# Stores of the last stage issued by ScalarE instead of SyncE

**Trace summary.** How to read it: one execution, slowest core, us unless ns; L and a number is a source line. 1 busy time by engine, 2 the same in 40 slices (tenths; PEclk the granted TensorE clock), 3 DMA queues, 4 the chain that set the end, 5 groups by cost and what they waited for, 6 DMA issues and landing times.

```text
span 2265.9 us, 34395 instructions
## 1 busy us (share of the span) xinstructions
PE 1780.6 (79%) x10072; PEld 986.1 (44%) x10072; DVE 1359.7 (60%) x3074; ACT 623.1 (27%) x1833; POOL 1341.1 (59%) x1257
## 2 busy tenths in 40 slices
PE   1879999996588887888859999887777777877711
PEld 0745454553366665666644457664111111111110
DVE  7265555556866666666664355442666666666686
ACT  0010000002565555655544433333000000000075
POOL 2067777776477777777741114336777777777600
PEclk9979999998799999999988999998999999999955
DMA  4623333422599999999974443444999999999976
GB/s 153 212 63 89 105 106 87 111 82 103 208 358 364 353 364 353 361 357 356 364 263 130 149 149 122 139 149 148 361 366 357 356 352 361 353 358 357 334 248 210
DMA packets 191505, 555.73 MB, mean 245 GB/s; under 512 B 46530, under 2 KB 49730, under 8 KB 191340
## 3 DMA queue, kind: packets, MB, share of 16 engines
q0 software_dynamic: 136576, 413.57, 50.5%
q1 hardware_dynamic: 46508, 121.84, 17.3%
q10 hardware_dynamic: 8256, 18.40, 2.2%
HBM read 550.55 MB, written 52.43 MB: 266 GB/s over the span
## 4 chain that ended last, share of the span: by engine, by line
PE 36%; DMA 31%; POOL 11%; issue 9%; DVE 8%; ACT 2%; SPq 1%; POOLq 0%; DVEq 0%; ACTq 0%
PE psum L617 15%; DMA rows<-y_rows,row_index 13%; DMA rows<-xp_rows,row_index 13%; POOL rows L484 8%; PE psum L733 6%; PE psum L684 5%; PE psum L691 4%; DMA rows<-xp_rows 3%; PE psum L577 2%; POOL sums L520 2%; DMA rows<-x_pairs 2%; POOL rows L515 1%; ACT rows L857 1%; DVE sums L1152 1%; DVE sums L1002 1%
## 5 line engine op out<-in xcount | busy, mean ns | idle before, releaser
L1241 DVE TENSOR_TENSOR sums<-sums,psum 128x522 f32 (+1 forms) x880 | 610.3, 694 | 409.4 <-PE psum L691 205.2
L691 PE MATMUL psum<-rows,hots 128*64 128x512 f32 x1760 | 457.4, 611 | 132.6 <-DMA rows<-y_rows,row_index 115.2
L684 PE MATMUL psum<-rows,hots 128*64 128x256 f32 x3520 | 467.7, 391 | 109.8 <-DMA rows<-xp_rows,row_index 71.7
L484 POOL DMA_INDIRECT rows<-xp_rows,row_index x440 | 439.7, 999 | 159.7 <-issue 88.5
L484 POOL DMA_INDIRECT rows<-y_rows,row_index x440 | 439.8, 999 | 136.5 <-issue 84.7
L477 POOL DMA_INDIRECT sums<-source_scores,row_index x296 | 312.2, 1055 | 174.0 <-issue 89.9
L836 ACT ACTIVATE hots<-hots,vals 128x64 f32<-128x64 f32 x1320 | 329.3, 334 | 231.0 <-DVE hots L1211 227.9
L617 PE MATMUL psum<-Wt,rows 128*128 128x512 f32 x800 | 352.8, 600 | 0.0
L684 PEld LDWEIGHTS psum<-rows,hots 128*64 128x64 f32 x3520 | 261.9, 137 | 163.8 <-issue 72.3
L691 PEld LDWEIGHTS psum<-rows,hots 128*64 128x64 f32 x1760 | 109.7, 136 | 479.9 <-DVE sums L1241 248.2
L617 PEld LDWEIGHTS psum<-Wt,rows 128*128 128x128 f32 x800 | 151.8, 192 | 181.5 <-issue 181.5
(11 more groups left out here) (227 smaller groups left out, 1596.4 us busy)
## 6 DMA issues: line engine op xcount, KB each, us to landing
rows<-x_pairs SPq DMA_DIRECT2D x50, 512.0 KB, 5.3
rows<-xT SPq DMA_DIRECT2D x40, 512.0 KB, 4.2
xp_rows<-rows ACTq DMA_DIRECT2D x25, 512.0 KB, 5.0
rows<-xp_rows SPq DMA_DIRECT2D x50, 256.0 KB, 5.0
x_pairs<-rows SPq DMA_DIRECT2D x25, 512.0 KB, 3.7
y_rows<-sums SPq DMA_DIRECT2D x25, 512.0 KB, 2.6
out<-rows SPq DMA_DIRECT2D x48, 256.0 KB, 3.5
Wt<-W SPq DMA_DIRECT2D x2, 4096.0 KB, 15.2
```

What stands on the lines that cost most here:

```text
L484: gp.indirect_dma_start(row_ring[u % RING], None, table, bass.IndirectOffsetOnAxis(ap=row_index[:, u:u + 1], axis=0), bounds_check=NP - 1, ...
L684: pe.matmul(psum[f * WIN:(f + 1) * WIN, 2 * b, c * C:(c + 1) * C], hot_slots[:, slot, h * WIN:(h + 1) * WIN], row_ring[k][:, h * C:(h + 1) ...
L691: ins = pe.matmul(psum[f * WIN:(f + 1) * WIN, 2 * b, :], hot_slots[:, slot, 0:WIN], row_ring[k][:, f * 512:(f + 1) * 512], start=True, sto ...
L1241: v.tensor_tensor(to, to, psum_flat[:, at:at + wide], ALU.add).then_inc(s[f"sums_taken{layer}"], 1)
```

**Timings so far.**

| what | value |
|---|---|
| median of three runs | 2272.63 us |
| the profiled execution's own time | 2267.72 us |
| its span | 2265.9 us |
| busy PE / DVE / ACT / POOL | 1780.6 / 1359.7 / 623.1 / 1341.1 us |
| first and last store issue of the stage | 2163.0 and about 2254 us |

**Computes.**

```python
x = _layernorm(x + _L0_gnn_ref(x, edge_index, W0, att_src, att_dst, bias0))   # attention, 4 heads
x = _layernorm(x + _L1_gnn_ref(x, edge_weight, W1, bias1, src, dst))          # weighted graph conv.
# the end of _L1_gnn_ref:
agg = segment_sum(msg, dst, num_segments=n) * rsqrt(deg_in)[:, None]
return relu(agg @ W + b)
# _layernorm: (x - mean) / sqrt(var + 1e-5) over the 1024 features
```

**Patch.**

`store_out` moves, unaltered, from SyncE's program to ScalarE's. SyncE runs only the loads (and the waits for all stores at the end). ScalarE issues the two stores of tile j right behind the normalizing operations of tile j, after it has waited for `out_ready`.

```diff
@@ SyncE
             for j in range(NT):
                 if j + 3 < NT:
                     load_x1(j + 3)
-                store_out(j)
@@ ScalarE
+            def store_out(j):
+                b = j % 4
+                eng.wait_ge(s["out_ready"], j + 1)
+                for f in range(2):
+                    part = by_window(mix1[b][f * WIN:(f + 1) * WIN, :])
+                    if j < NT - 1:
+                        eng.dma_start(out[j * P:(j + 1) * P, f * 512:(f + 1) * 512].rearrange("(w d) c -> d w c", w=2), part) \
+                            .then_inc(s[f"out_stored{b}"], 16)
...
             for j in range(NT):
                 deviate(1, j)
                 if j + 2 < NT:
                     settle(j + 2)
                 apply_norm(1, j, mix1[j % 4], "out_ready")
+                store_out(j)
```

More of the change, by code:

```diff
@@ L436, in load_x1 @@
                 eng.dma_start(x1_in[j % 4], x1_dram[j * P:(j + 1) * P, :]).then_inc(s[f"x1_in{j % 4}"], 16)
[L438 to L448, removed]
             assert 0 < N - (NT - 1) * P <= WIN
@@ L923, in settle @@
                 ins.then_inc(s["settled"], 1)
+            def store_out(j):
[6 more added lines that the diff above has]
+                            .then_inc(s[f"out_stored{b}"], 16)
+                    else:
+                        left = N - j * P
+                        eng.dma_start(out[j * P:N, f * 512:(f + 1) * 512], part[0:left, 0, :]).then_inc(s[f"out_stored{b}"], 16)
             settle(0)
```

**Effect.** The kernel needs nearly the same time, 0.35% more.

The changed kernel takes 2280.28 us (median of 14 runs, 2276.0 to 2287.17), the kernel before, run beside it, 2271.76 us (14 runs). The ratio is 1.0035, with a 95% interval of 1.0025 to 1.0044: 8.5 us slower.

What follows compares the result with a forecast made beforehand. ScalarE's in-order work, with two store issues a tile, was to bound the last stage: 4.20 plus about 0.15 makes 4.35 us against 3.93, over some 22 tiles +9 us, giving 2282 us, range 2268 to 2288 us.

Steps and rivals of the forecast that it cites:

- loads issued behind the previous tile's stores hold VectorE up: Last stage: loads wait behind the previous tile's stores, costing VectorE 10.8 us over 13 tiles, which should go.
- the loop between VectorE and ScalarE: Last stage: a tile passing back and forth between the two engines, without late loads, would take about 3.45 us.
- ScalarE sets the pace: Last stage: in-order store issues put ScalarE at 4.35 us a tile, overrunning its 1.09 us idle before the square root.
- the loads' gain: Last stage: loads running up to four tiles ahead save up to 0.45 us a tile, unseen while VectorE waits for ScalarE.
- strongest rival: Last stage: stores take 0.25 us each on ScalarE, a tile 3.6 us, kernel 2265 us; chance of faster by over 0.2%: 0.14.
- 4.35 us of work a tile: ScalarE, last stage: 0.11 to the settling, settling 1.32, normalizing 1.52, stores 1.25, in sum 4.20, plus about 0.15 us.
- hand-overs: Last stage: time between ScalarE's operations and issues, estimated at about 0.15 us a tile.
- +9 us from 22 steady tiles: Last stage: 4.35 - 3.93 us a tile over some 22 steady tiles, a loss of 9 us.

**Why the prediction was right.**

The main cause of the loss is the issuing of two stores on ScalarE in every tile of the last stage. ScalarE starts each transfer itself, in order with its computing, and each start took 0.62 us. That makes ScalarE's work 4.18 us a tile, where the stage had taken 3.90 us a tile before. With the stores on ScalarE and SyncE waiting again for each normalization before the next load, the kernel took 2279.99 us, like the change's 2280.28; with one of the two stores given back to SyncE, and the loads early, the steady tile was shorter by 0.62 us and the kernel took 2263.52 us.

Point by point:

- The prediction said that loads issued behind the previous tile's stores hold VectorE up, and that the change ends this. Right: of the waits for loads only the first tile's is left, which the kernel before had too. It put the loop between VectorE and ScalarE, free of late loads and of store issues, at about 3.45 us a tile (3.93 less 0.45 us, which is 3.48). With nothing but the loads moved one tile earlier, and the stores left on SyncE, the tile took 3.42 us and the kernel 2261.23 us against 2270.83.
- It said that the next tile's operations stand behind the store issues, so that ScalarE sets the pace and the loads' gain is not seen. Right: ScalarE stands still for 32.3 us in all ahead of its square roots while it issues stores, and with the loads held back the time was the same.
- It put an issue at 0.6 us a store on ScalarE, as on SyncE, where its strongest rival, a gain, took 0.25 us from ScalarE's earlier issues (0.344 us for 512 KB). Right: 0.623 us, and the rival did not come.
- It gave ScalarE 4.35 us of work a tile: 4.20 us of operations and issues, read from the trace of before, and an estimated 0.15 us of hand-overs between them. Somewhat too long: 4.18 us. The hand-overs were 0.08 us, and the settling and the normalization behind it overlap by 0.09 us, which pays for them.
- It counted +9 us from 22 steady tiles. They gave 92.27 - 85.72 = 6.55 us. A further 7.05 - 5.39 = 1.66 us came in the last two tiles, which the prediction left out: there is no settling, but ScalarE still issues the stores ahead of the next square root. The two errors nearly cancelled, so it is partly luck that the forecast of 2282 us stands only 1.7 us beside the measured 2280.28; the mechanism and the sign are not luck.

The Trainium skill says in "DMA: Bandwidth & Descriptors", section "Issuing engines are not separate DMA queues", that starting transfers on several engines saves only the sequencer's time to start them, "which is usually small relative to the DMA itself". The rows agree on the ratio, 0.62 us against a median of 4.6 us until a store landed. But what it was small against did not matter: the landing was off the path, and two starts were 30% of ScalarE's tile.

The same stage holds a gain that this change hid. It came, 9.6 us in all, from loads that are one tile earlier in SyncE's order, without moving a store.

**What to carry to other kernels.**

Before transfers are moved to another engine's queue, add the issue time of each one to that engine's work per tile, and compare the sum with the tile's time, not with the engine's idle share over the kernel: ScalarE was busy for 27% of this one, and still became the limit of the stage. The sum is a lower bound: with the issues moved behind the next square root, ahead of a settling for which VectorE waits, the tile took 4.40 us and the kernel 2284.01 us. Where loads are late because they stand behind stores in one queue, first move the loads up in that queue, if buffers are free; here that took no more memory. When a change joins a gain and a cost, run each half alone: here the early loads alone made -9.6 us, the stores on ScalarE alone +9.2, and both together +8.5, because the gain is hidden as soon as the cost sets the pace.

**What the runs showed that was not expected.**

The issue time of one and the same load differed with what stood ahead of it in its queue. These are the loads of 512 KB (issue in ns, min/median/max): first in the kernel before, where a load stands behind two stores, then in the changed kernel, where SyncE issues loads alone, then in the kernel before with its loads one tile earlier, and last with that and one of the two stores on each engine:

```profile
L436 SPq DMA_DIRECT2D rows<-x_pairs x25: 319/715/1181, 2151.6 to 2241.7; - x25
...
L436 SPq DMA_DIRECT2D rows<-x_pairs x25: 319/320/432, 2159.3 to 2246.0; - x25
...
L436 SPq DMA_DIRECT2D rows<-x_pairs x25: 319/877/1371, 2154.6 to 2232.0; - x25
...
L436 SPq DMA_DIRECT2D rows<-x_pairs x25: 320/593/1276, 2153.2 to 2233.9; - x25
```

In the changed kernel with SyncE's wait put back, a load starts at the same moment as ScalarE's stores, and its median issue was 0.319 us, so stores issued by another engine did not lengthen it. The stores did not vary so: 0.60 us on SyncE and 0.62 to 0.64 us on ScalarE, alone or in pairs. Their issue was thus longer than that of a lone load of twice the bytes. What makes it so, the stores' layout or something else, was not tried.
